# Splitting the adjacency four tiles at a time, and taking products one position sooner

**Profiler page.** The page is one execution under the profiler, slowest core; times in us unless marked ns, Lnnn a source line. Parts: engine busy times, 40 slices in busy tenths (PEclk is TensorE's granted clock), DMA queues, the critical chain, the costliest instruction groups (busy, mean ns, idle before and its releaser), DMA issues.

```text
span 909.7 us, 12922 instructions
## 1 busy us (share of the span) xinstructions
PE 898.6 (99%) x3982; PEld 736.3 (81%) x3982; DVE 855.8 (94%) x1422; ACT 727.8 (80%) x1263; POOL 284.4 (31%) x260
## 2 busy tenths in 40 slices
PE   8999999999999999999999999999999999999997
PEld 5788888888888888888888888888888888888886
DVE  7999999999999999999999989889999999999997
ACT  8888888887777777777777877777788788788784
POOL 6774455554424425345345242223000000000000
PEclk9999999999999999999999999999999999999999
DMA  8076776686887787787877777779999999999992
GB/s 329 28 277 252 278 294 254 261 314 268 319 313 289 293 312 291 290 300 290 307 286 300 289 290 295 296 279 345 403 378 397 409 406 399 411 403 403 408 399 89
DMA packets 44852, 283.04 MB, mean 311 GB/s; under 512 B 4976, under 2 KB 5488, under 8 KB 12016
## 3 DMA queue, kind: packets, MB, share of 16 engines
q1 hardware_dynamic: 42336, 278.09, 79.2%
q10 hardware_dynamic: 2448, 4.13, 1.2%
HBM read 278.00 MB, written 4.19 MB: 310 GB/s over the span
## 4 chain that ended last, share of the span: by engine, by line
PE 95%; DVE 2%; ACT 1%; issue 1%; DMA 0%; DVEq 0%
PE bank L816 25%; PE bank L811 25%; PE bank L813 25%; PE bank L776 6%; PE bank L782 6%; PE bank L777 6%; PE bank L868 1%; DVE part L580 1%; PE bank L750 1%; DVE lo_ring L536 1%; DVE parts L548 0%; PE bank L856 0%; ACT hi_ring L444 0%; ACT scaled L425 0%; DMA acc_sb<-first 0%
## 5 line engine op out<-in xcount | busy, mean ns | idle before, releaser
L536 DVE TENSOR_TENSOR lo_ring<-a_ring,hi_ring 128x1024 fp32r<-128x1024 f32 x512 | 611.2, 1233 | 35.1 <-ACT hi_ring L444 34.1
L444 ACT CAST hi_ring<-a_ring 128x1024 fp32r<-128x1024 f32 x512 | 530.9, 1058 | 114.8 <-PE bank L816 114.3
L811 PE MATMUL bank<-hi_ring,mix_lo 128*128 128x512 f32 x1018 | 397.5, 390 | 0.0
L813 PE MATMUL bank<-hi_ring,mix_hi 128*128 128x512 f32 x1018 | 396.2, 389 | 0.0
L816 PE MATMUL bank<-lo_ring,mix_hi 128*128 128x512 f32 x1018 | 313.6, 389 | 0.2 <-DVE lo_ring L536 0.2
L816 PEld LDWEIGHTS bank<-lo_ring,mix_hi 128*128 128x128 f32 x1018 | 191.0, 188 | 40.6 <-DVE lo_ring L536 0.7
L813 PEld LDWEIGHTS bank<-hi_ring,mix_hi 128*128 128x128 f32 x1018 | 191.1, 188 | 39.2
L811 PEld LDWEIGHTS bank<-hi_ring,mix_lo 128*128 128x128 f32 x1018 | 191.1, 188 | 39.2
L358 POOL TENSOR_TENSOR scaled<-scaled 128x512 f32<-128x512 f32 x64 | 83.4, 1302 | 329.5 <-DVE lo_ring L536 328.8
L425 ACT ACTIVATE scaled<-bank,node 128x128 f32<-128x128 f32 x512 | 146.6, 379 | 17.7 <-PE bank L782 13.4
L580 DVE SCALAR_TENSOR_TENSOR part<-bank,node,part 128x128 f32<-128x128 f32 x384 | 105.0, 342 | 0.6 <-DVE part L580 0.2
(11 more groups left out here) (58 smaller groups left out, 282.9 us busy)
## 6 DMA issues: line engine op xcount, KB each, us to landing
a_ring<-adj SPq DMA_DIRECT2D x256, 1024.0 KB, 5.2
x_blk<-x_rows SPq DMA_DIRECT2D x16, 256.0 KB, 5.4
xT<-x_cols SPq DMA_DIRECT2D x15, 256.0 KB, 4.9
out<-o_sb ACTq DMA_DIRECT2D x15, 256.0 KB, 7.7
acc_sb<-W SPq DMA_DIRECT2D x4, 256.0 KB, 4.1
acc_sb<-first SPq DMA_DIRECT2D x1, 320.0 KB, 3.3
out<-o_sb ACTq DMA_DIRECT2D x1, 128.0 KB, 1.7
acc_sb<-b SPq DMA_DIRECT2D x1, 64.0 KB, 4.6
```

What stands on the lines that cost most here:

```text
L444: nc.scalar.copy(hi_ring[:, x % RING], a_ring[:, i % AR, 2 * (x % 2):2 * (x % 2) + 2]).then_inc(hi_done, 1)
L536: nc.vector.tensor_tensor(lo_ring[:, x % RING], a_ring[:, i % AR, 2 * (x % 2):2 * (x % 2) + 2], hi_ring[:, x % RING], ALU.subtract).then_i ...
L811: nc.tensor.matmul(sums, mix_lo[:, slot(t + n)], hi_ring[:, s, n], start=(x == first[u] and n == 0), stop=False)
L813: nc.tensor.matmul(sums, mix_hi[:, slot(t + n)], hi_ring[:, s, n], start=False, stop=False)
```

**Timings so far.**

| what | value |
|---|---|
| median of the timed runs | 912.65 us |
| the profiled execution: its time, its span | 911.48 us, 909.7 us |
| TensorE matmul, busy | 898.6 us (99%) |
| VectorE, busy | 855.8 us (94%) |
| ScalarE, busy | 727.8 us (80%) |
| GpSimd, busy | 284.4 us (31%) |
| lower parts, VectorE | 512 instructions, 611.2 us |
| upper parts, ScalarE | 512 instructions, 530.9 us |

**Reference program.**

```python
# x: 8192 x 128, adj: 8192 x 8192, W1: 128 x 16, W2: 16 x 128 x 128, b: 16 x 128
node = h @ W1
hw = jnp.einsum('nc,kcf->nkf', h, W2)
x = jnp.einsum('nk,nkf->nf', node, hw)
x = adj @ x
x = x + node @ b
return jax.nn.relu(x)
...
x = _layernorm(x + _L0_gnn_ref(x, adj, L0_gnn_W1, L0_gnn_W2, L0_gnn_b), axis=-1)
```

**Modification.** ScalarE and VectorE handle a quad (four tiles) with one instruction each, at even positions. The ring keeps its six pair places, now filled two at a time, so a quad waits until both pairs that lay there are used. `hi_done` and `lo_done` count quads. `BEHIND`, the largest distance between the position of a product on TensorE and the position at which it is taken up, goes from 7 to 6.

```diff
-BEHIND = 7
+BEHIND = 6
...
-                    sp.wait_ge(lo_done, 2 * (i - AR + 1))
+                    sp.wait_ge(lo_done, i - AR + 1)
...
-                    pool.wait_ge(lo_done, burst_at(w) + 1)
+                    pool.wait_ge(lo_done, burst_at(w) // 2 + 1)
...
             def hi_part(x):
 
                 i = x // 2
-                if x % 2 == 0:
-                    act.wait_ge(a_in[i % AR], 16 * (i // AR + 1))
+                act.wait_ge(a_in[i % AR], 16 * (i // AR + 1))
                 if x >= RING:
 
-                    act.wait_ge(used, x - RING + 1)
-                nc.scalar.copy(hi_ring[:, x % RING], a_ring[:, i % AR, 2 * (x % 2):2 * (x % 2) + 2]
+                    act.wait_ge(used, x + 2 - RING)
+                nc.scalar.copy(hi_ring[:, x % RING:x % RING + 2].rearrange("p s n r -> p (s n) r"), a_ring[:, i % AR]
                                ).then_inc(hi_done, 1)
...
-                if j in (5, 7):
-                    hi_part((j - 5) // 2)
+                if j == 7:
+                    hi_part(0)
...
-                if AHEAD <= x < PAIRS:
+                if AHEAD <= x < PAIRS and x % 2 == 0:
                     hi_part(x)
...
             def lo_part(x):
 
                 i = x // 2
-                dve.wait_ge(hi_done, x + 1)
+                dve.wait_ge(hi_done, i + 1)
                 if x >= RING:
 
-                    dve.wait_ge(used, x - RING + 1)
-                nc.vector.tensor_tensor(lo_ring[:, x % RING], a_ring[:, i % AR, 2 * (x % 2):2 * (x % 2) + 2],
-                                        hi_ring[:, x % RING], ALU.subtract).then_inc(lo_done, 1)
+                    dve.wait_ge(used, x + 2 - RING)
+                slots = slice(x % RING, x % RING + 2)
+                nc.vector.tensor_tensor(lo_ring[:, slots].rearrange("p s n r -> p (s n) r"), a_ring[:, i % AR],
+                                        hi_ring[:, slots].rearrange("p s n r -> p (s n) r"), ALU.subtract
+                                        ).then_inc(lo_done, 1)
...
-                if 0 <= x < PAIRS:
+                if 0 <= x < PAIRS and x % 2 == 0:
                     lo_part(x)
...
-                pe.wait_ge(hi_done, x + 1)
+                pe.wait_ge(hi_done, x // 2 + 1)
...
-                pe.wait_ge(lo_done, x + 1)
+                pe.wait_ge(lo_done, x // 2 + 1)
```

**Outcome.** The edit cost 5.9% of the run time.

The changed kernel takes 965.71 us (median of 4 runs, 964.45 to 966.91) against 912.24 us for the kernel before in the same comparison; the ratio is 1.059 (95% interval 1.0577 to 1.0603). The profiled execution has a span of 964.0 us, 54.3 us more than before.

A forecast was written before the change was run, and what follows sets the result against it. The prediction took TensorE to bound the kernel; a longer loop from drain to drain in fifteen blocks was to add 40 us and waiting products about 2, giving 954 us, range 930 to 968.

The forecast's parts named there:

- TensorE bounds the kernel: Product and last stages: TensorE issues a matmul every 0.226 us without a gap; shorter ScalarE and VectorE time buys nothing itself.
- a loop from drain to drain in the last stage: Last stage: transposes, upper and lower parts, residual, scales, normalising and drain in series take 19.4 to 19.7 us against 16.9.
- the 0.8 us that the sum allowed for hand-overs: Last stage, loop from drain to drain: about 0.8 us for hand-overs, within the 19.4 to 19.7 us.
- The sum, 40 us for fifteen blocks: Last stage: the longer loop from drain to drain, over fifteen blocks, adds 40 us.
- About 2 us for products that wait: Some products on TensorE that now wait add about 2 us.
- Taking products one position sooner keeps their stage nearly whole: Stage with products: taking the products one position sooner keeps this stage nearly whole; no size given.
- The way to an end that is not slower: Saved fixed costs let ScalarE and VectorE run ahead, drain meets transposes, TensorE stays full, 911 us; faster 0.03, same 0.03.

**Why the prediction was right on direction and loop, and what it missed.**

The kernel went from 912.24 to 965.71 us (ratio 1.059); forecast were 954 us, within 930 to 968, and 94% for slower.

Some words used below: an upper part is ScalarE's rounded copy of the adjacency, a lower part VectorE's difference, and TensorE needs both. A quad is four tiles, or two pairs; the ring holds the parts of six pairs until TensorE has used them. The drain is VectorE's addition of 0.7 us that empties a block's bank, which TensorE then transposes. The last stage is the last chunk of columns, where no products with W2 are left.

**TensorE bounds the kernel, so shorter ScalarE and VectorE time buys nothing: right.** ScalarE's busy time fell by 34.2 us and VectorE's by 17.5, and the kernel still became slower.

**The main cause, a loop from drain to drain in the last stage: right in its mechanism and, at the full clock, in its size.** With one instruction for four tiles, an upper part takes 1.9 us, and only then the lower part starts, 2.3 us; the block's drain on VectorE stands behind both, TensorE's transposes wait for the drain, and the pair behind the transposes frees the next places of the ring. That closes a loop through residual, scales and normalising; it was summed to 19.4 to 19.7 us against 16.9 before, and the traced blocks at the full clock take 19.4 us. One step of the sum differs: behind the normalising it has two upper parts and a lower part (6.0 us), and the trace one upper part and two lower parts (6.3 us, 710.45 to 716.77), as the second upper part is ready before VectorE is; the 0.8 us that the sum allowed for hand-overs covered this. Two runs show that this loop is where the time went. With the drain alone put ahead of the lower part, everything else as in the change, the kernel took 923.46 us: 42.3 of 53.5 us came back, what the clock had taken among them (mean granted clock 0.998). With the normalising and the store put behind both upper parts that the drain needs, it took 933.90 us, and a block 18.05 us.

**The sum, 40 us for fifteen blocks: too small, since the clock was left out.** Of the 54.3 us by which the span grew, 46.1 lie between the first and the fifteenth drain of the last stage. About 34.7 us of it are the longer loop, and 11.4 us the granted clock, for which the forecast had no term: behind about 2.07 us of idle at the transposes it fell to 0.57 to 0.61 over the next 4 us in 9 of 15 cases, and such a block took 20.85 us instead of 19.43. Where the wait was held to 1.0 us (normalising put behind both upper parts) or 1.6 us (upper parts made pair by pair), the mean clock was 0.998 and 1.000.

**About 2 us for products that wait: too small, and only in part for that reason.** Up to its first drain in the last stage the kernel lost 6.2 us; 0.9 of it is the lateness of that drain itself, for which TensorE then waits. Of the other 5.3 us about half fall between 30 and 100 us, where TensorE starts 290 matmuls instead of 302; it waits there 1.9 us for lower parts (0.2 before). Over the whole run its products wait 2.6 us for VectorE's sums instead of 1.9.

**Taking products one position sooner keeps their stage nearly whole: right.** With the largest distance put back from 6 positions to 7, the changed kernel took 1005.86 us, all of the extra 40 us in the stage with products.

**The way to an end that is not slower, in which ScalarE and VectorE run far enough ahead that the drain is in time, didn't open.** ScalarE and VectorE can't use their saved time to run ahead, because the ring's places limit how far: VectorE was busy for 79.0 of 100 us in the last stage, 97.5 before, and ScalarE waited 170.4 us for places instead of 114.3.

**What stays open.** How the loss divides between the later release and the longer instructions is not settled as a sum. The kernel before with only the later release (a quad waits until both its places are free) took 936.96 us and lost more in the product stage than the whole change (first drain at 662.95 us instead of 652.19 before and 658.40 after), probably because it kept the products seven positions behind, which was not tried apart; in the last stage it lost 1.0 us a block. Nor was it tried what a larger ring would give.

The Trainium skill (Perfetto Trace Analysis, "Optimization Strategy") says that the same gap again and again on the engine that should be full can mean too few buffers. The trace has such a gap, 2.05 to 2.07 us at 14 of 15 transposes; here a changed order on VectorE, with as many buffers, took most of it away.

**What to carry to other kernels.**

Merging two instructions of a producer saves its fixed cost (here 0.20 and 0.16 us a quad) but adds the length of what was merged into it to every chain that goes through it (here 0.86 us for an upper part, 1915 - 1058 ns, and 1.07 us for a lower part, 2307 - 1233 ns), and both when two merged instructions follow one another; if the engine that bounds the kernel is another one, only the second counts. Look for a small consumer that stands behind the merged instruction in program order (here a 0.7 us drain for which TensorE waits) and sum the whole loop from it back to itself, not only the last few steps: an engine that shows 100% busy, as TensorE did, can already lie at the edge of such a loop: drains were 16.88 us apart before, and VectorE went from one to the next with 0.4 us of idle. Try to move that consumer ahead of the long instruction before merging; here that left 923.46 us, still 1.2% above the kernel before.

**What was not expected of the hardware.**

TensorE's granted clock fell behind idle spells of only 2.07 us in an otherwise full engine, and not each time: behind 9 of 15 waits at the transposes, to 0.57 to 0.61 over 4 us, with 12 or 13 matmuls started instead of 19. That added 1.4 us to a block on top of the wait itself. Waits of 1.0 to 1.6 us, as often, left the mean clock at 0.998 to 1.000.
